# Giving out the sorted rows of a routed expert layer in pages, group by group, so that rows are stored while later groups are routed

**Trace summary.** One profiled execution on the slowest core, in us unless ns is written; L12 is line 12 of the kernel. 1 busy time (PEld: TensorE's weight loads), 2 busy tenths in 40 slices (PEclk: granted clock), 3 DMA queues, 4 the chain that ended last, 5 costly groups with the idle time before them and its releaser, 6 DMA issues. The chain is left out here.

```text
span 792.7 us, 15796 instructions
## 1 busy us (share of the span) xinstructions
PE 621.6 (78%) x4866; PEld 545.3 (69%) x4866; DVE 513.5 (65%) x1334; ACT 375.0 (47%) x868; POOL 436.0 (55%) x479
## 2 busy tenths in 40 slices
PE   2929986879968799961699459794997788676897
PEld 2629986479956499951599437673876677565887
DVE  6415542646616456523366379999879999997835
ACT  4514542235532245420255258766577777774221
POOL 8634550635532545506355312769579999988610
PEclk9859995899985999955799868875799999998557
DMA  9963424134420234221122200000000000000001
GB/s 175 337 173 98 106 72 115 46 81 103 110 85 19 65 90 110 80 60 40 53 72 70 84 1 2 1 2 0 1 1 1 0 1 1 1 1 1 2 2 53
DMA packets 64014, 45.91 MB, mean 58 GB/s; under 512 B 10611, under 2 KB 56723, under 8 KB 63955
## 3 DMA queue, kind: packets, MB, share of 16 engines
q1 hardware_dynamic: 57938, 32.78, 16.8%
q0 software_dynamic: 6016, 12.40, 4.3%
HBM read 23.46 MB, written 21.69 MB: 57 GB/s over the span
## 5 line engine op out<-in xcount | busy, mean ns | idle before, releaser
L598 POOL DMA_INDIRECT results<-wdec,slot_id x124 | 130.3, 1051 | 142.6 <-DVE slot_w L930 106.3
L1654 PE MATMUL PS<-xTs,swt 128*128 128x128 f32 x992 | 136.9, 283 | 0.0
L1664 PE MATMUL PS<-swt,hbuf 128*128 128x128 f32 x992 | 131.5, 276 | 0.8 <-DVE swt L933 0.8
L1301 ACT ACTIVATE hbuf<-PS 128x512 f32<-128x512 f32 x124 | 74.0, 597 | 122.1 <-PE PS L1654 122.0
L1654 PEld LDWEIGHTS PS<-xTs,swt 128*128 128x128 f32 x992 | 126.3, 200 | 0.4 <-issue 0.2
L1664 PEld LDWEIGHTS PS<-swt,hbuf 128*128 128x128 f32 x992 | 121.5, 193 | 1.0 <-DVE swt L933 1.0
L585 POOL DMA_INDIRECT sorted_x<-xrow,pos x64 | 61.6, 962 | 85.7 <-DVE pos L862 67.5
L922 DVE COPY swt<-W1s 128x512 f32 x124 | 54.2, 437 | 73.1 <-issue 43.5
L1832 PEld LDWEIGHTS PS<-ident,W1s 128*128 128x128 f32 x512 | 66.1, 207 | 16.3 <-issue 12.8
L1832 PE MATMUL PS<-ident,W1s 128*128 128x128 f32 x512 | 68.8, 292 | 8.4 <-POOL W1s L685 8.4
L924 DVE COPY xTs<-PS 128x128 f32<-128x128 f32 x124 | 35.8, 288 | 57.9 <-PE PS L1648 57.3
(11 more groups left out here) (312 smaller groups left out, 1341.3 us busy)
## 6 DMA issues: line engine op xcount, KB each, us to landing
hbuf<-sorted_x SPq DMA_DIRECT2D x124, 65.0 KB
sorted_x<-slotbuf SPq DMA_DIRECT2D x93, 65.0 KB
W1s<-in_L_ffn_W_dram SPq DMA_DIRECT2D x1, 4096.0 KB, 25.8
xrow<-results SPq DMA_DIRECT2D x16, 256.0 KB, 4.0
sorted_x<-slotbuf SPq DMA_DIRECT2D x1, 2015.0 KB, 14.8
results<-wdec,slot_id POOLq DMA_INDIRECT x124
xres<-in_L_attn_x_dram SPq DMA_DIRECT2D x4, 256.0 KB, 3.5
sorted_x<-xrow,pos POOLq DMA_INDIRECT x64, 2.3
```

Source lines behind the costliest of these rows:

```text
L598: pool.indirect_dma_start(y_dram[:, :], bass.IndirectOffsetOnAxis(ap=slot_id[:, r:r + 1], axis=0), yring[:, r, :], None).then_inc(y_put[r] ...
L1301: act.activation(hTs[:, (c - 1) % 2, :], PS[:, 2 + (c - 1) % 2, :], ACT.Silu).then_inc(h_act, 1)
L1654: m = pe.matmul(PS[:, 2 + n, f * P:(f + 1) * P], w1st[:, n, f * P:(f + 1) * P], xTs[:, n, :], start=True, stop=True)
L1664: m = pe.matmul(PS[:, 4 + n, 0:D], hTs[:, n, f * P:(f + 1) * P], w2st[:, n, f * D:(f + 1) * D], start=(f == 0), stop=(f == FC - 1))
```

**Old kernel.**

| what | us |
|---|---|
| measured, median of 3 runs | 789.31 |
| the profiled execution's own time | 794.48 |
| its span | 792.7 |
| busy: PE, DVE, POOL, ACT | 621.6, 513.5, 436.0, 375.0 |
| the 64 indirect stores of sorted rows, one | 0.962 |
| layer 3: store 1 begins, store 2 begins | 360.97, 362.24 |
| layer 0: `pos` written, q/k/v copied out by ACT from, to | 28.44, 30.85, 40.26 |
| layer 0: last store begins, first sorted tile transposed | 49.02, 53.39 |
| layer 1: tokens transposed, first sorted tile transposed | 123.69, 165.00 |
| layer 3: first sorted tile transposed | 384.22 |

**Reference program.**

```python
def _unipool_layer(xt, router, W1, W2):
    logits = xt @ router
    probs = jax.nn.softmax(logits, axis=-1)
    w = jnp.max(probs, axis=-1)
    idx = jnp.argmax(probs, axis=-1)

    def body(acc, params):
        w1, w2, i = params
        h = jax.nn.silu(xt @ w1) @ w2
        sel = jnp.where(idx == i, w, 0.0)
        return (acc + sel[:, None] * h, None)
    out, _ = jax.lax.scan(body, jnp.zeros_like(xt), (W1, W2, jnp.arange(W1.shape[0])))
    return out
...
def step(carry, router):
    return (_unipool_layer(carry, router, W1, W2), None)
xt, _ = jax.lax.scan(step, xt, routers)
```

**Modification.** Each expert's rows no longer lie together. A page is one tile of 128 rows; when a group of four tiles is routed, each expert gets the pages that its rows so far need and does not have, behind all pages given out before. So `pos` of a group needs only the groups up to it. VectorE's routing becomes one pass per group (`route_group`), which waits for that group's exponentials and ranks, and GpSimd stores a group's four tiles as soon as its `pos` is there. The expert of each sorted tile comes from a comparison with the page ends of all groups (`route_tiles`), after the last group. TensorE recounts the earlier tiles in each group, in the logit banks; q/k/v wait for all four `pos`, attention also for `tile_w`. ScalarE takes the exponentials by group, and loads tables by small dummy activations ahead of the tiles and behind them. GpSimd makes the masks of the second block after layer 0's tiles instead of at the start (not shown).

```diff
             for l in range(L):
 
                 pool.wait_ge(xs_cleared[l], 16 * (NS if l else 1))
-                pool.wait_ge(pos_ready, l + 1)
-                for t in range(NT):
-                    pool.indirect_dma_start(xs_dram[l][:, :], bass.IndirectOffsetOnAxis(ap=pos[:, t:t + 1], axis=0),
-                                            xrow[:, t, :], None).then_inc(scattered, 16)
+                for g in range(NG):
+                    pool.wait_ge(pos_ready, l * NG + g + 1)
+                    for t in range(g * G, (g + 1) * G):
+                        pool.indirect_dma_start(xs_dram[l][:, :], bass.IndirectOffsetOnAxis(ap=pos[:, t:t + 1], axis=0),
+                                                xrow[:, t, :], None).then_inc(scattered, 16)
...
+                if l == 0:
+                    second_block_masks()
...
-            def route(l):
+            def route_group(l, g):
+
                 ne = E + 1 if l == 0 else E
...
+                tt = slice(g * G, (g + 1) * G)
+                dve.wait_ge(logits_mm, l * NG + g + 1)
+                lg = PS[:, LOGIT_BANKS[g], 0:G * ne].rearrange("p (t e) -> p t e", t=G)
+                if l == 0:
+                    dve.tensor_scalar(ldec[:, 0, tt], lg[:, :, E], bd[:, 0:1], None, ALU.add).then_inc(dec_eps, 1)
+                step(dve.tensor_reduce(mx[:, tt], lg[:, :, 0:E], AX_X, ALU.max))
+                dve.tensor_tensor(sh[:, tt, :], lg[:, :, 0:E], mx[:, tt].unsqueeze(2).to_broadcast([P, G, E]),
+                                  ALU.subtract).then_inc(shifted, 1)
+                dve.wait_ge(shifted, l * NG + g + 1)
+
+                step(dve.scalar_tensor_tensor(out=rt[:, tt, :], in0=sh[:, tt, :], scalar=0.0,
+                                              in1=rev[:, :].unsqueeze(1).to_broadcast([P, G, E]),
+                                              op0=ALU.is_ge, op1=ALU.mult))
+                step(dve.tensor_reduce(first[:, tt], rt[:, tt, :], AX_X, ALU.max))
+                dve.tensor_tensor(hot[:, tt, :], rt[:, tt, :], first[:, tt].unsqueeze(2).to_broadcast([P, G, E]),
+                                  ALU.is_equal).then_inc(hot_ready, 1)
+                dve.wait_ge(exp_done, l * NG + g + 1)
+                step(dve.tensor_reduce(esum[:, tt], ex[:, tt, :], AX_X, ALU.add))
+                inverse = mark(dve.reciprocal(xrow[:, tt, D + 1], esum[:, tt]))
+
+                dve.wait_ge(rank_mm, l * NG + g + 1)
+                step(dve.tensor_scalar(room[:, 1, :], PS[:, LOGIT_BANKS[g], 2 * P:2 * P + E], (P - 1) / 2, ROUND * P, ALU.add, ALU.add))
+                if g == 0:
+                    step(dve.tensor_scalar(room[:, 1, :], room[:, 1, :], ROUND * P, None, ALU.subtract))
+                    new = room[:, 1, :]
+                else:
+                    step(dve.tensor_scalar(room[:, 1, :], room[:, 1, :], ROUND * P, None, ALU.subtract))
+                    step(dve.tensor_tensor(added[:, :], room[:, 1, :], room[:, 0, :], ALU.subtract))
+                    new = added[:, :]
+                step(dve.tensor_tensor_scan(ends[:, g, :], one_e[:, :], new, 0.0, ALU.mult, ALU.add))
+                if g:
+                    step(dve.tensor_scalar(ends[:, g, :], ends[:, g, :], ends[:, g - 1, E - 1:E], None, ALU.add))
+                step(dve.tensor_tensor(shift[:, 1, :], ends[:, g, :], room[:, 1, :], ALU.subtract))
+                rank = PS[:, LOGIT_BANKS[g], P:P + G * E].rearrange("p (t e) -> p t e", t=G)
+
+                def each(v):
+                    return v.unsqueeze(1).to_broadcast([P, G, E])
+
+                if g == 0:
+                    step(dve.tensor_tensor(behind[:, 0, :, :], rank, each(shift[:, 1, :]), ALU.add))
+                    mark(dve.tensor_copy(shift[:, 0, :], shift[:, 1, :]))
+                else:
+                    mark(dve.tensor_tensor(behind[:, 0, :, :], rank, each(room[:, 0, :]), ALU.is_ge))
+                    step(dve.tensor_tensor(shift[:, 1, :], shift[:, 1, :], shift[:, 0, :], ALU.subtract))
+                    mark(dve.tensor_tensor(behind[:, 1, :, :], rank, each(shift[:, 0, :]), ALU.add))
+                    step(dve.tensor_tensor(behind[:, 0, :, :], behind[:, 0, :, :], each(shift[:, 1, :]), ALU.mult))
+                    step(dve.tensor_tensor(behind[:, 0, :, :], behind[:, 0, :, :], behind[:, 1, :, :], ALU.add))
+                dve.wait_ge(hot_ready, l * NG + g + 1)
+                step(dve.tensor_tensor(rt[:, tt, :], behind[:, 0, :, :], hot[:, tt, :], ALU.mult))
+                dve.wait_ge(dve_seq, inverse)
                 with nc.allow_low_precision(reason="whole numbers, one of them not zero"):
-                    dve.tensor_reduce(pos[:, :], rt[:, :, :], AX_X, ALU.add).then_inc(pos_ready, 1)
-
-                step(dve.tensor_tensor(tcmp[:, :, :], ecnt[:, 1, :].unsqueeze(1).to_broadcast([P, NS, E]),
-                                       tix[:, :].unsqueeze(2).to_broadcast([P, NS, E]), ALU.is_le))
-                step(dve.tensor_reduce(texp[:, 0, :], tcmp[:, :, :], AX_X, ALU.add))
-                dve.tensor_scalar(tile_w[:, :], texp[:, 0, :], float(E - 1), float(FF), ALU.min, ALU.mult).then_inc(te_ready, 1)
+                    dve.tensor_reduce(pos[:, tt], rt[:, tt, :], AX_X, ALU.add).then_inc(pos_ready, 1)
+                if g and g < NG - 1:
+                    step(dve.scalar_tensor_tensor(out=shift[:, 1, :], in0=added[:, :], scalar=0.0, in1=shift[:, 1, :],
+                                                  op0=ALU.is_gt, op1=ALU.mult))
+                    mark(dve.tensor_tensor(shift[:, 0, :], shift[:, 0, :], shift[:, 1, :], ALU.add))
+                step(dve.tensor_copy(room[:, 0, :], room[:, 1, :]))
+
+            def route_tiles(l):
+
+                for n in range(2):
+                    step(dve.tensor_tensor(passed_end, ends[:, 2 * n:2 * n + 2, :].rearrange("p g e -> p (g e)").unsqueeze(1)
+                                           .to_broadcast([P, NS, 2 * E]),
+                                           row_of[:, :].unsqueeze(2).to_broadcast([P, NS, 2 * E]), ALU.is_le))
+                    step(dve.tensor_reduce(texp[:, n, :], passed_end, AX_X, ALU.add))
+                step(dve.tensor_tensor(texp[:, 0, :], texp[:, 0, :], texp[:, 1, :], ALU.add))
+                step(dve.tensor_scalar(texp[:, 1, :], texp[:, 0, :], 1.0 / E, -(E - 1) / (2 * E), ALU.mult, ALU.add))
+                step(dve.tensor_scalar(texp[:, 1, :], texp[:, 1, :], ROUND, None, ALU.add))
+                step(dve.tensor_scalar(texp[:, 1, :], texp[:, 1, :], ROUND, -float(E), ALU.subtract, ALU.mult))
+                step(dve.tensor_tensor(texp[:, 0, :], texp[:, 0, :], texp[:, 1, :], ALU.add))
+                dve.tensor_scalar(tile_w[:, :], texp[:, 0, :], float(FF), None, ALU.mult).then_inc(te_ready, 1)
                 dve.wait_ge(te_ready, l + 1)
 
...
-                route(l)
+                for g in range(NG):
+                    route_group(l, g)
+                route_tiles(l)
...
+            def preload(func):
+
+                act.activation(table_out[:, :], one_e[:, 0:1], func)
...
-                for g in range(NG):
-                    tokens_T(l, g)
-                act.wait_ge(shifted, NG * (l + 1))
-                act.activation(ex[:, :, :], sh[:, :, :], ACT.Exp).then_inc(exp_done, 1)
+                for g in range(NG + 2):
+                    if g < NG:
+                        tokens_T(l, g)
+                    if g >= 2:
+                        tt = slice((g - 2) * G, (g - 1) * G)
+                        act.wait_ge(shifted, NG * l + g - 1)
+                        act.activation(ex[:, tt, :], sh[:, tt, :], ACT.Exp).then_inc(exp_done, 1)
...
+                preload(ACT.Silu)
...
+                preload(ACT.Exp if l + 1 < L else ACT.Sqrt)
...
             def ranks(l, g):
 
+                tiles = range(g * G, (g + 1) * G)
+                o = PS[:, LOGIT_BANKS[g], P:P + G * E]
+                o_count = PS[:, LOGIT_BANKS[g], 2 * P:2 * P + E]
                 pe.wait_ge(hot_ready, l * NG + g + 1)
-                tiles = range(g * G, (g + 1) * G)
-                pe.matmul(PS[:, 3, g * G * E:(g + 1) * G * E], ltri[:, :],
-                          hot[:, tiles.start:tiles.stop, :].rearrange("p t e -> p (t e)"), start=False, stop=False)
-                for t in tiles:
-                    if t < NT - 1:
-                        later = PS[:, 3, (t + 1) * E:NT * E].rearrange("p (t e) -> p t e", e=E)
-                        pe.matmul(later, ones_bf[:, :], hot[:, t:t + 1, :].to_broadcast([P, NT - 1 - t, E]),
-                                  start=False, stop=(t == NT - 2))
-                for t in tiles:
-                    m = pe.matmul(PS[:, 4, 0:E], ones_bf[:, :], hot[:, t, :], start=(t == 0), stop=(t == NT - 1))
-                if g == NG - 1:
-                    m.then_inc(rank_mm, 1)
+                pe.matmul(o, ltri[:, :], hot[:, tiles.start:tiles.stop, :].rearrange("p t e -> p (t e)"), start=True, stop=False)
+                for t in range(tiles.start):
```

(85 more changed lines are left out.)

**Effect.** The edit cost 3.0% of the run time.

The changed kernel takes 814.68 us against 791.17 us of the kernel before in the same runs: ratio 1.0305, 95% interval 1.0274 to 1.0336. It is 3% slower.

| stretch, us | before | after | difference |
|---|---|---|---|
| start to the token loads behind layer 0 | 120.49 | 120.55 | +0.1 |
| layer 1: transposes to the next token loads | 107.15 | 118.96 | +11.8 |
| layer 2: the same | 107.23 | 118.93 | +11.7 |
| layer 3: the same | 105.00 | 101.95 | -3.1 |
| second block, from its token loads on | 343.42 | 341.34 | -2.1 |

What follows compares the result with a forecast made beforehand. The prediction took each layer to be bound by routing then 16 GpSimd stores, with VectorE setting the pace after the change; 34 (layers 1 and 2) + 6 (layer 0) + 1 (layer 3), about +41 us, gave 829 us, range 810 to 844.

Steps and rivals of the forecast that it cites:

- The direction: Whole kernel: slower, chance 0.92; within 0.03, faster by over 0.5% 0.05.
- main mechanism: Layers 1 and 2: attention waits for `tile_w`, starting some 20 us later; about +17 us in each layer.
- three terms: Sum by layers: 34 us for layers 1 and 2, 6 for layer 0, 1 for layer 3.
- attention takes 22 us from `pos` to the first staged weights and ends together with the stores: Layers 1 and 2 before the change: 22 us of attention; last store begins 2.3 us before the first staged weights.
- attention starts some 20 us later: Layers 1 and 2: attention waits for `tile_w`, some 20 us later; already loaded tiles give 2 to 3 us back.
- VectorE needs 7 to 8 us for a later group: Routing: about 22 dependent steps 0.26 us apart plus 2 to 3 us waiting for ranks, against 5 us for four stores.
- the last store ends where it ended before: Stores of sorted rows: VectorE sets the pace, fourth `pos` some 31 us after the transposes, last store's end unchanged.
- a loss of 1: Layer 3: change of -2 to +4 us, entered in the sum as 1 us.
- layer 0 loses 6 us behind q/k/v: Layer 0: q/k/v wait for the fourth `pos` and end behind the stores, about +6 us.
- the table loads of ScalarE stood in waits already: ScalarE's table loads: already stood in waits; no term for them in the sum.
- The way to the other side: VectorE keeps up, attention starts about 8 us later, mostly hidden; layers 0 and 3 gain 6 us each; about 782 us.

**Why the prediction was right, and what was too large in it.**

The direction and the main mechanism were right. The main cause of the slower time is that attention starts about 15 us later in two layers and is as long as before. It had been hidden behind the stores: with attention left out, the kernel before stayed at 794.28 us (792.39 with it), while the changed kernel fell from 814.68 to 781.84 us. So without attention the page scheme pays, and the change is slow only through what it does to attention.

The size was too large: a loss of 41 us was added up (on 789.31 that makes 830; 829 was forecast, from 810 to 844), and 23.5 us were measured, 814.68 us, near the low end. Each of its three terms was too large, layers 1 and 2, layer 0 and layer 3; the steps behind them:

- That attention takes 22 us from `pos` to the first staged weights and ends together with the stores: right. Before, the scores of layer 1 began at 141.04 and the weights were staged at 162.96; after, 155.92 and 177.81, again 21.9 us.
- That attention starts some 20 us later: 14.9 us. Of these, 8.7 us are the fourth group's rows (25.5 us after the transposes in place of 16.8) and 6.2 us the experts of the tiles, which attention had not waited for. With these computed inside attention, where VectorE waits, the kernel took 801.79 us, so that part was worth 12.9 us over two layers.
- That VectorE needs 7 to 8 us for a later group, 2 to 3 of them waiting for its ranks: mis-sized, and this term made the sum too large. The rows of the groups in layer 1 came 5.0, 5.7 and 5.9 us apart. The longest wait of a later group, from the last group's one-hot rows to its counts, was 1.7 us (144.87 to 146.58), part of it filled with other steps: the 32 rank matmuls are short, 16 of them took 0.57 us. The steps themselves came in below 0.26 us each: the 23 of the second group took 4.8 us, as those on 16 columns start 0.21 us apart. The last `pos` came at 25.5 us after the transposes, where 31 was forecast, and `tile_w` at 31.9 in place of 38. Hence 11.8 us per layer in place of 17.
- That the last store ends where it ended before: wrong by the same term. At 5 to 6 us a group VectorE nearly keeps up with four stores (5.1 us), and the last store began 4.3 us earlier in layer 3 and 6.3 us in layer 1. (For layer 3 before, the forecast took the 15.9 us at which `pos` ends, and counted the 20.2 us to the last store from its begin at 15.5: 0.4 us too much.) Layer 3 gained 3.1 us where a loss of 1 was taken; but in the kernel before without attention its unchanged layer 3 was as short (102.1 us; 102.0 in the changed kernel, 105.0 before), at a granted clock of 0.90 in place of 0.50 in the router's products, so this gain hangs on the clock of the execution.
- That layer 0 loses 6 us behind q/k/v: 0.1 us in this trace. The first product of its tiles came at 57.53 in place of 55.45, but the third tile's came at 60.80 against 60.76: before, the first tiles came after an idle stretch and at a granted clock of 0.50, the 1.2 GHz level (1.92 us for eight products), while after the change TensorE came straight from q/k/v, the clock was 1.00, the 2.4 GHz level (1.13 us), and four tiles were loaded. The Trainium skill, "TensorE: Matmul & The Clock Gate", "Part 1: The HAM clock gate", has the array at the lower of these levels after idling and at the higher one once it is busy; the trace agrees. Some luck is in the 0.1: the three variants of the changed kernel (without attention, without its wait for the experts of the tiles, and with these inside attention), whose layer 0 is the same, reached the next token loads at 121.6 to 121.8 us in place of 120.55, as their first tokens were transposed more slowly (1.09 us for four in place of 0.63).
- That the table loads of ScalarE stood in waits already: right as far as the traces show. One takes 1.28 us in both kernels; the one moved ahead of the next layer ran at 117.11 us, while the next tokens were loaded from 120.55 on and transposed from 123.68 on. The Trainium skill, "ScalarE: Activation LUTs", "What ACT_TABLE_LOAD costs", states 1283 ns, which is the trace's number. The activation behind the load began 1.30 us after it, so the trace shows no more than that being paid. No run put the loads back alone.
- The second block was 2.1 us shorter in the trace of the changed kernel (341.3 us). This is not counted for the change: it took 343.1 to 343.7 us in the profiles of the kernel before, the kernel before without attention and all three variants of the changed kernel.

The way to the other side that the prediction named, 782 us with VectorE keeping up and attention mostly hidden, came half true: the stores ended earlier, but attention then had nothing left to hide behind.

**What to carry to other kernels.**

Before splitting a step so that its first part can start earlier, list who waits for its last part. Here the stores needed the first group, but attention needed the last, which came 8.7 us later, and two chains that had ended together left no slack to take that in. Then look at what is put in front of the late part: the experts of the tiles, which attention does not need, stood ahead of it, and computing them inside attention's own waits took back 12.9 of the 23.5 us. A chain that looks free because it ends with another (attention, removed at no gain) is on the path as soon as the other gets shorter.

**What the runs showed of the hardware that was not expected.**

The first store of the fourth group took 1.9 us in every layer of the changed kernel, nearly all others 0.97. It began 0.16 us after VectorE's comparison of 992 elements, and ended 0.85 us after that comparison's end:

```profile
149.49 1.19 DVE L896 TENSOR_TENSOR plane_tmp<-ends,row_of 128x992 f32<-128x992 f32 x1
149.65 1.88 POOL L593 DMA_INDIRECT sorted_x<-xrow,pos  x1 [1.05 <-DVE pos L886]
...
151.84 0.97 POOL L593 DMA_INDIRECT sorted_x<-xrow,pos  x1 [0.30 <-issue]
151.94 1.19 DVE L896 TENSOR_TENSOR plane_tmp<-ends,row_of 128x992 f32<-128x992 f32 x1
```

A store that began 0.1 us ahead of such a comparison kept its 0.97 us. In the run that computes the experts of the tiles inside attention, the comparison of layer 1 began 0.17 us behind the store (151.64 and 151.47), and the store took 0.97 us there, but again 1.86 and 1.87 us in layers 0 and 3, where the order was as before. So here an indirect store that starts inside this comparison, whose two inputs lie in SBUF, lasts until 0.8 us past its end. The Trainium skill, "SBUF — State Buffer", "SBUF: two separate sides", says that whichever of a VectorE operation with two SBUF inputs and a GpSimd operation that reads SBUF starts first holds the shared port for its whole length. The trace agrees for a store that comes second; a comparison that came second was not held up, it took 1.19 us in either order. The stores became 0.9 us a layer longer by this; what that costs the kernel was not tried by itself.

A gap without attention left TensorE of the kernel before at a granted clock of 0.50 (with it 0.73), and the first tile's results came later after the first product, by 0.6 us in layer 1 and 1.2 in layer 2; in the changed kernel, where with attention the tiles begin at a clock of 1.00, by 1.2 and 1.9 us. So work that is hidden in a gap can also pay for the clock of what follows; what of it reaches the end of a layer differs, as the tiles stop at other places too (in layer 1 of the changed kernel they took 64.0 us either way).
